# Expert 0 multiplied ahead of the norm's factor, the first tile's operations in another order, and a semaphore for each image's products

### What does this kernel compute?

```python
# L0, L1: the mixture (8 experts, top 2, hidden size 1024)
x_pool = x.mean(axis=(2, 3))
x_norm = (x_pool - mu) / jnp.sqrt(var + EPS) * gamma + beta
logits = x_norm @ wg.T + bg
top_vals, top_idx = jax.lax.top_k(logits, TOP_K)
gate_w = jax.nn.softmax(top_vals, axis=-1)
...
h = jax.nn.silu(jnp.einsum('bd,ehd->beh', x_norm, w1) + b1)
expert_out = jnp.einsum('beh,edh->bed', h, w2) + b2
return x + ffn_out[:, :, None, None]
# L2 (batch norm; L3 is the same with group norms over 32 groups)
out = jax.nn.relu(bn(conv(x, conv1_w), bn1_g, bn1_b, bn1_m, bn1_v))
om = conv(out, off_w, pad=1, bias=off_b)
off_x, off_y, m = (om[:, 0:9], om[:, 9:18], om[:, 18:27])
mask = jax.nn.sigmoid(m)
out = deform_conv3x3(out, off_x, off_y, mask, conv2_w)
out = jax.nn.relu(bn(out, bn2_g, bn2_b, bn2_m, bn2_v))
out = bn(conv(out, conv3_w), bn3_g, bn3_b, bn3_m, bn3_v)
return jax.nn.relu(out + x)
```

### Which lines change?

Expert 0's first product in each mixture takes the centred mean times gamma, ahead of the norm's factor, with beta as column 129; VectorE multiplies the result by the factor afterwards, and ScalarE applies SiLU with a bias from that column. Expert 1's first product is issued ahead of expert 0's second one. Most of the `keep_warm` matmuls around the norm are gone, and the last raw convolution is split around the variance product. In the bottlenecks' first tile the operations of TensorE, ScalarE and VectorE stand in another order. The semaphore `g_ready` becomes one for each image, and in 24 steps image 1 is copied ahead of image 0. Declarations of semaphores and the constant table's added column (EPS * PIX * PIX) are left out here.

```diff
         gate7 = in_st(B)
+        b1x = in_st(HT)
+        xg = [v[:, 0:KD * (B + 1)].rearrange("p (k b) -> p k b", k=KD) for v in (xc2[:], sq[:])]
+        XG_BANKS = ((0, 0, 3), (1, 3, 6), (6, 6, HT))
...
+            po.wait_ge(ld_cst, 16)
+            for l in range(NL):
+                po.tensor_copy(xg[l][:, :, B:B + 1], gb[:, l, 1, :].unsqueeze(2)).then_inc(beta_in, 1)
             l5, l6 = TILES - 3, TILES - 2
             for t in range(l6):
...
             def mixture(l):
-                act.wait_ge(ve_ready, l + 1)
-                step(act.activation(rs[:, 3, :], rs[:, 0, :], ACT.Ln))
+                act.wait_ge(xc_ready, l + 1)
+                act.activation(xg[l][:, 1, 0:B], xc[:, 1, :], ACT.Copy, scale=gb[:, l, 0, 1:2]).then_inc(xg_ready, 1)
+                act.wait_ge(ln_var, l + 1)
+                act.activation(rs[:, 3, :], bank[7][:, 0:B], ACT.Ln, bias=cst[:, C_EPSX:C_EPSX + 1]).then_inc(log_ready, 1)
+                act.wait_ge(log_ready, l + 1)
                 act.activation(rs[:, 1, :], rs[:, 3, :], ACT.Exp, scale=-0.5).then_inc(sd_ready, 1)
+                act.wait_ge(xr_ready, l + 1)
+                act.activation(xn[:, 1, :], xc[:, 1, :], ACT.Identity, bias=gb[:, l, 1, 1:2],
+                               scale=gb[:, l, 0, 1:2]).then_inc(xn_ready, 1)
                 if l == 0:
                     raw_evac(TILES - 1)
                 act.wait_ge(negmax_ready, l + 1)
                 act.activation(gate[:, 1, :], gate[:, 0, :], ACT.Exp, bias=gcol[:, 0:1]).then_inc(exp_ready, 1)
                 table("silu_and_others")
-                for e in range(E):
+                for i, (_, lo, hi) in enumerate(XG_BANKS):
+                    act.wait_ge(zr_ready, 3 * l + i + 1)
+                    for ht in range(lo, hi):
+                        ins = act.activation(h_t[:, 0, ht, :], h_t[:, 0, ht, :], ACT.Silu, bias=b1x[:, ht:ht + 1])
+                        if ht % 4 == 3:
+                            ins.then_inc(z_free, 1)
+                for e in range(1, E):
                     g = l * E + e
                     if g >= 2:
                         act.wait_ge(y_done, g - 1)
...
-                for h in range(2):
+                for h in range(2 if w > 0 else 1):
                     ins = act.activation(om_sb[:, w % 2, h], bank[b + h][:, 0:P], ACT.Identity,
                                          bias=offb[:, VISITS[w][0], h:h + 1])
...
-                act.activation(g_sb[:, n % 2, i], pair((3, 6)[i])[:, :, 0:GW], ACT.Copy).then_inc(g_ready, 1)
+                act.activation(g_sb[:, n % 2, i], pair((3, 6)[i])[:, :, 0:GW], ACT.Copy).then_inc(g_ready[i], 1)
             def o2_free(n):
...
             out1_relu(0)
             out1_relu(1)
             om_evac(0, 0)
-            evac_g(0, 0)
             om_copy(0)
             mask_exp(0)
-            evac_g(0, 1)
+            evac_g(0, 0)
             first_abs_of(FIRST, first_d, first_abs)
             first_hat_of(FIRST, first_abs, first_hat)
+            evac_g(0, 1)
+            first_abs_of(REST, d_ready, abs_ready)
             om_evac(1)
-            first_abs_of(REST, d_ready, abs_ready)
-            om_copy(1)
             first_hat_of(REST, abs_ready, hat_ready)
-            mask_exp(1)
             act.wait_ge(t_done, 1)
             evac_s(0)
+            evac_g(1, 0)
+            om_copy(1)
+            evac_g(1, 1)
+            mask_exp(1)
             for n in range(STEPS):
                 v, q = n // QUADS, n % QUADS
                 a1, a2, a3 = (tile_of(v - i, 0) for i in (1, 2, 3))
...
                 if n + 1 < STEPS:
                     evac_s(n + 1)
-                    evac_g(n + 1, 0)
-                    evac_g(n + 1, 1)
+                if 0 < n < STEPS - 1:
+                    for i in (1, 0) if u1 is not None and q >= 2 or a1 is not None and q == 3 else (0, 1):
+                        evac_g(n + 1, i)
                 if n % 2 == 0 and 2 + n // 2 < TILES:
                     out1_relu(2 + n // 2)
                 if q == 0:
...
-                keep_warm(5, 4)
+                if l == 0:
+                    pe.wait_ge(raw_ready, TILES - 4)
+                    first_conv(3, 0, TILES - 1, [0])
+                else:
+                    keep_warm(5, 4)
                 pe.wait_ge(ln_sq, l + 1)
                 for k in range(KD):
                     ins = mm(bank[7][:, 0:B], lnw, xn[:, k, :], start=k == 0, stop=k == KD - 1)
                 ins.then_inc(ln_var, 1)
                 if l == 0:
-                    raw_conv(TILES - 1)
-                    keep_warm(5, 6)
-                else:
-                    keep_warm(5, 14)
-                if l == 0:
-                    pe.wait_ge(ld_cst, 16)
-                pe.wait_ge(xn_ready, l + 1)
+                    first_conv(3, 0, TILES - 1, [1]).then_inc(raw_done, 1)
+                def first_expert():
+                    g = l * E
+                    pe.wait_ge(beta_in, NL)
+                    pe.wait_ge(xg_ready, 2 * (l + 1))
+                    pe.wait_ge(ld_w1[g % SLOTS], 16 * (g // SLOTS + 1))
+                    if l == 0:
+                        pe.wait_ge(raw_ready, TILES - 2)
+                    else:
+                        pe.wait_ge(z_free, 2 * (g - 2) + 2)
+                    for b, lo, hi in XG_BANKS:
+                        for ht in range(lo, hi):
+                            c = (ht - lo) * (B + 1)
+                            for k in range(KD):
+                                ins = mm(bank[b][:, c:c + B + 1], w1r[g % SLOTS][:, k, ht * P:(ht + 1) * P],
+                                         xg[l][:, k, :], start=k == 0, stop=k == KD - 1)
+                        ins.then_inc(zx_done if lo == 0 else z_done, 1)
                 def first_weights(e, b):
                     g = l * E + e
                     if b == 0:
                         pe.wait_ge(ld_w1[g % SLOTS], 16 * (g // SLOTS + 1))
                     if g < 2:
-                        pe.wait_ge(raw_ready, TILES)
+                        pe.wait_ge(raw_ready, TILES - 1 + b)
                     else:
                         pe.wait_ge(z_free, 2 * (g - 2) + b + 1)
                     for q in range(4):
...
                                      start=False, stop=ht == HT - 1)
                     ins.then_inc(y_done, 1)
+                first_expert()
+                pe.wait_ge(xn_ready, 2 * (l + 1))
+                for k in range(KD):
+                    ins = mm(bank[7][:, D:D + E], xn[:, k, :], wg[:, l, k, :], start=k == 0, stop=k == KD - 1)
+                ins.then_inc(logits_done, 1)
+                first_weights(1, 0)
+                first_weights(1, 1)
                 for e in range(E - 1):
-                    first_weights(e, 0)
-                    if e == 0:
-                        for k in range(KD):
-                            ins = mm(bank[6][:, 0:E], xn[:, k, :], wg[:, l, k, :], start=k == 0, stop=k == KD - 1)
-                        ins.then_inc(logits_done, 1)
-                    first_weights(e, 1)
+                    if e > 1:
+                        first_weights(e, 0)
+                        first_weights(e, 1)
                     second_weights(e)
                     if e == 0:
...
+                    if w == 0 and h == 1:
+                        pe.wait_ge(first_om, 1)
                     ins = pe.transpose(bank[2][:, S_OM + h * P:S_OM + (h + 1) * P], om_sb[:, w % 2, h], ident)
                 ins.then_inc(om_t_done, 1)
...
+            def products(n, images=(0, 1)):
                 (l, t), q = VISITS[n // QUADS], n % QUADS
                 if q == 0:
                     pe.wait_ge((LA, LB)[l].out1_ready, t + 1)
-                for i in range(2):
+                for i in images:
                     if n > 0:
-                        pe.wait_ge(g_ready, 2 * n - 1 + i)
+                        pe.wait_ge(g_ready[i], n)
                     if i == 0:
                         if n > 0:
...
                 pe.wait_ge(s_ready, n + 1)
-                pe.wait_ge(g_ready, 2 * n + 2)
+                for i in range(2):
+                    pe.wait_ge(g_ready[i], n + 1)
                 for i in range(2):
                     c = (2 * q + i) * PIX
...
             pe.wait_ge(c1f_ready, 1)
             off_conv(0, 0)
-            products(0)
+            products(0, [0])
             om_turn(0)
-            pe.wait_ge(g_ready, 1)
+            products(0, [1])
+            pe.wait_ge(g_ready[0], 1)
             off_conv(1)
-            keep_warm(5, 5)
+            keep_warm(5, 3)
+            turn(0)
             pe.wait_ge(om_t_ready, 1)
+            turn_ninth(0)
+            products(1)
+            pe.wait_ge(s_ready, 1)
             om_turn(1)
-            turn(0)
-            pe.wait_ge(om_t_ready, 2)
-            turn_ninth(0)
-            keep_warm(5, 6)
             for n in range(STEPS):
                 v, q = n // QUADS, n % QUADS
                 a1, a2 = tile_of(v - 1, 0), tile_of(v - 2, 0)
...
```

(63 more changed lines are left out.)

### Where does the old version spend its time?

One profiled execution on the slowest core, in us unless ns is written; L12 is line 12 of the kernel. 1 busy time (PEld: TensorE's weight loads), 2 busy tenths in 40 slices (PEclk: granted clock), 3 DMA queues, 4 the chain that ended last, 5 costly groups with the idle time before them and its releaser, 6 DMA issues. The chain is left out here.

```text
span 550.8 us, 17976 instructions
## 1 busy us (share of the span) xinstructions
PE 495.4 (90%) x7888; PEld 370.5 (67%) x7888; DVE 343.8 (62%) x545; ACT 353.5 (64%) x658; POOL 27.5 (5%) x49
## 2 busy tenths in 40 slices
PE   3789999899999999999999999998889989989880
PEld 1279999899997766666756666567566666665560
DVE  4840002310027577767677666667869998999896
ACT  1233332333337888877887878868768778788666
POOL 0000000000000000000000000000010301203340
PEclk9999999999999999999999999999999999999995
DMA  8999987367000000000000000000000102112025
GB/s 338 415 420 386 334 317 302 143 228 316 1 1 4 4 3 2 2 4 1 4 2 2 4 2 2 2 3 4 1 4 2 62 20 77 42 40 79 26 91 190
DMA packets 12267, 53.45 MB, mean 97 GB/s; under 512 B 1176, under 2 KB 1432, under 8 KB 8096
## 3 DMA queue, kind: packets, MB, share of 16 engines
q1 hardware_dynamic: 12048, 52.19, 24.6%
q10 hardware_dynamic: 144, 0.13, 0.1%
HBM read 43.93 MB, written 8.39 MB: 95 GB/s over the span
## 5 line engine op out<-in xcount | busy, mean ns | idle before, releaser
L940 PEld LDWEIGHTS psum<-s_src,g_sb 128*64 128x64 f32 x2560 | 79.8, 138 | 31.8 <-issue 22.9
L1215 DVE TENSOR_TENSOR st<-arena 128x576 f32<-128x576 f32 x128 | 90.8, 751 | 0.8
L940 PE MATMUL psum<-s_src,g_sb 128*64 128x64 f32 x2560 | 88.7, 224 | 0.0
L917 PE MATMUL psum<-c2w,out 64*64 64x320 f32 x1024 | 85.1, 442 | 0.7 <-DVE arena L1296 0.7
L509 ACT ACTIVATE g_sb<-psum 128x640 f32<-128x640 f32 x128 | 83.3, 708 | 0.7 <-PE psum L917 0.6
L423 ACT ACTIVATE s_src<-psum,cst 128x128 f32<-128x128 f32 x128 | 36.4, 370 | 68.6 <-PE psum L778 68.5
L501 ACT ACTIVATE s_src<-psum 128x1152 f32<-128x1152 f32 x64 | 72.0, 1125 | 11.8 <-PE psum L896 11.8
L891 PEld LDWEIGHTS psum<-cst,st 128*128 128x128 f32 x512 | 55.0, 141 | 29.5 <-issue 23.3
L891 PE MATMUL psum<-cst,st 128*128 128x128 f32 x512 | 70.3, 280 | 3.6 <-issue 2.2
L778 PE MATMUL psum<-st,arena 128*128 128x128 f32 x512 | 60.5, 276 | 0.2 <-issue 0.2
L778 PEld LDWEIGHTS psum<-st,arena 128*128 128x128 f32 x512 | 59.4, 192 | 1.4 <-issue 0.5
(11 more groups left out here) (155 smaller groups left out, 614.8 us busy)
## 6 DMA issues: line engine op xcount, KB each, us to landing
arena<-in_w SPq DMA_DIRECT2D x32, 1024.0 KB, 7.7
x<-in_x SPq DMA_DIRECT2D x16, 512.0 KB, 10.3
out_y<-x SPq DMA_DIRECT2D x15, 512.0 KB, 3.1
c2w<-in_c2w SPq DMA_DIRECT2D x1, 640.0 KB
cst<-in_consts SPq DMA_DIRECT2D x1, 546.5 KB, 15.9
out_y<-x SPq DMA_DIRECT2D x2, 256.0 KB, 2.6
offw<-in_offw SPq DMA_DIRECT2D x2, 144.0 KB
c3w<-in_c3w SPq DMA_DIRECT2D x2, 128.0 KB
```

The costliest lines, as they stand in the source:

```text
L917: ins = mm(bank[(3, 6)[i] + h][tap * CB:(tap + 1) * CB, 0:GW], out1[r, c:c + PIX], c2w[r, l, tap, :], start=True, stop=True)
L940: ins = mm(bank[5][h * CB:(h + 1) * CB, c:c + PIX], g_sb[:, n % 2, i, h, j * CB:(j + 1) * CB], s_src[:, n % 2, chunk, i * PIX:(i + 1) * PI ...
L1215: dv.tensor_tensor(st[:, 2 * (n % 2) + h, :].rearrange("p (k a b) -> p k a b", k=TAPS, a=IMG_H), spread(hats[:, w % 4, h, q, 1], 3, full), ...
```

### What were the times without the change?

| what | value |
| --- | --- |
| time, median of 3 (lowest to highest) | 551.44 us (550.7 to 552.12) |
| time of the profiled execution | 552.86 us |
| its span | 550.8 us |
| mean granted TensorE clock | 0.989 |
| TensorE matmuls busy | 495.4 us (90%) |
| VectorE busy | 343.8 us (62%) |
| ScalarE busy | 353.5 us (64%) |
| GpSimd busy | 27.5 us (5%) |

### Did it help?

The edit saved 2.8% of the run time.

The changed kernel takes 536.73 us (median of 4, 535.61 to 537.18), beside 551.78 us for the kernel before in the same comparison (550.7 to 552.49, 4 runs): a ratio of 0.9722, 95% interval 0.9708 to 0.9736. That is 15.05 us faster; 10.4 us were forecast, and the time lies 0.8 us under the range. The span of the profiled execution fell from 550.8 to 534.1 us, by 16.7 us. That is more than the 15.05 us of the medians, because the profiled execution of the kernel before took 552.86 us, 1.1 us above its median, and the time outside the span is 2.0 us in it and 2.6 us in the changed kernel. What follows from the traces adds up to the 16.7 us.

The account below looks back on a forecast made before the run. TensorE was taken to bound the kernel nearly everywhere (495.4 of 550.8 us busy). 551.44 - 8.3 (mixtures) - 0.3 (first tile) - 2.0 (steady steps) = 540.8; forecast 541.0 us, 8 times in 10 between 537.5 and 545.0.

Parts of the forecast that it names:

- The mixtures: Both layers' mixtures: padding and waits for ScalarE's table load and SiLU close, 4.5 us in layer 1, 3.8 in layer 0.
- A deduction of 0.35 us in each layer: Mixtures: 0.35 us of the gain comes back as wider products and later logits, leaving 4.5 us in layer 1.
- all of it stays: Behind the mixtures: weights came in time before and TensorE limits until the last expert, so the 8.3 us stay.
- The first tile: Bottlenecks' first tile: step 0's sums start some 1.3 us sooner, but VectorE and ScalarE pieces still wait; 0.3 us gained.
- The steady steps: Convolution 3 and the offset convolution: 2 us of 7.9 gained, as the sums then wait for the same ScalarE copies.
- The way to slower: Swapped steps' sums held 0.35 us each (8.4 us), expert gap half filled (4), first tile loses 0.9: 556.7 us; slower 0.02.
- its small part: First tile, within the slower case: the offset convolution waits for a later copy and loses 0.9 us.

### Why was the prediction wrong?

The direction was right, with the size too small: 10.4 us forecast, 15.05 us measured. The misses went both ways: some 7 us more than forecast in the steady steps, 0.8 us more in the mixtures, and 2.8 us less in the first tile. That the time came as near to the range as 0.8 us is therefore partly luck.

The main cause of the measured outcome is two gains of about equal size: 9.1 us inside the mixtures, where TensorE no longer waits for the norm and for SiLU, and 9.2 us between step 0 and step 63 of the bottlenecks, where it no longer waits for ScalarE to copy both images' products out of PSUM: such waits fell from 13.9 to 2.3 us, and with the copies' semaphores and order alone the lead grew by 8.6 us over the same steps. About 2.5 us is lost between the two. 9.68 us at the mixtures' end (with 0.54 us from an earlier start), less 2.52, plus 9.16, plus 0.43 us behind step 63 are the 16.7 us by which the spans of the two traces differ; the medians of the times differ by 15.05 us.

The mixtures. Forecast 8.3 us, found 9.1. The mechanism was right in each part: the first product starts behind the variance product, and expert 1's first product covers SiLU. A deduction of 0.35 us in each layer for wider products and later logits was too much: 32 matmuls of 129 columns took 3.74 us, those of 128 columns 3.73 or 3.74 us in the kernel before. That all of it stays, however, was not right: with this part alone the mixtures ended 9.0 us sooner, but the kernel took 547.43 us, only 4.7 us less.

The first tile. Forecast 0.3 us to the good; found 2.5 us lost up to step 0. The step that failed is that only waits between engines were counted. The first offset convolution stood still for 2.10 us although no other engine held it, where TensorE's program goes from one fetched piece of 256 instructions to the next, and the granted clock fell to its 1.2 GHz level behind that (the half clock: 0.50 from 160 to 162 us), which cost the second one 1.0 us. With 24 matmuls whose result is not read added far ahead (96 instructions), in the input's waiting time, both were gone and step 0 came 3.3 us earlier; with 64, which is one whole piece more, the stretch was back (1.82 us). The new order itself was worth about what was forecast for it: 0.5 us at step 0, both with the first tile's order alone and in the changed kernel with the 24 matmuls. That the first tile's order alone left the time as it was (552.18 us beside 552.09) is the half clock again: its third offset convolution took 3.79 us instead of 2.05 behind a wait of 2.2 us.

The steady steps. This is the step that took the total out of the range. The prediction counted 2 us of 7.9, since "the sums then wait for the same copies". Twice wrong. First, the sum left out convolution 1, which waited for the same copies: 5.0 us in 8 waits, hidden in the page in a row of 17.4 us idle that names the input's transfers (12.4 us) as the main releaser. What remained of that row, 5.0 us, was the missing term. Second, the sums wait for nothing more: in both traces their matmuls have 0.0 us of idle time before them, and their weight loads wait for ScalarE's weights for the same 5.4 us. As I read it, a copy deferred by one place, 0.7 us, is still in time because a convolution of 1.1 us or more and the next turns lie in between. With a semaphore for each image and the swapped order of the two copies alone the kernel took 543.35 us, 8.7 us less; with the semaphores but the old order 551.24 us, 0.9 us less. The order of the two copies is therefore what pays. What did come back was of another kind: with both alone, 13.3 us of waits for copies went and TensorE's waits for VectorE grew by 3.3 us (9.6 to 12.8).

The way to slower (swapped copies hold the sums by 0.35 us in 24 steps; the code swaps them in 21) did not occur. Of its small part, the offset convolution that waits for a later copy in the first tile, the longer wait was seen (1.5 us in the changed kernel, 0.9 before), but the copy was not late: it came 7.0 us sooner than before, and TensorE came to it sooner still.

The three parts alone add up to 4.7 + 8.7 - 0.1 = 13.3 us, and together they gave 15.05. The traces show one difference of that size: the half clock in the third offset convolution cost the first tile's order 1.7 us when it stood alone and did not come at that place in the changed kernel, where the wait ahead of it is 1.5 us, with a semaphore for each image, and not 2.2. But the changed kernel has a half clock of its own (1.0 us), and TensorE's stretches without releaser (idle time that no other engine ended) differ from kernel to kernel (2.4 us before, 4.4 in the changed one, 5.6 with the mixtures alone), so how the 1.7 us are made up was not separated.

### What carries over to other kernels?

Before estimating what a wait is worth, list the waits of the limiting engine by what ended them, over all lines: a row of the page names only its largest releaser, and what is left of its idle time can be the largest term. Where two copies free different buffers, signal them apart and copy first the one that the next work on the limiting engine needs; the signal alone gave 0.9 us here, and with the order it gave 8.7. And when a change shifts the program of an engine that issues very short instructions, compare the stretches with no releaser in the two traces before blaming the new order, and count the engine's instructions up to each: stretches that lie whole multiples of 256 apart, as all 33 did here to within one, are waits for the program and move when instructions are added or taken out ahead of them. Removing one such stretch by padding did not pay here (536.13 us beside 536.73), as others took its place.

### What did the runs show of the hardware?

The offset convolution issues 144 matmuls and as many weight loads in 2.05 us. In the changed kernel and in the six other variants some of the offset convolutions showed stretches without a releaser in front of their matmuls, of up to 2.1 us; the kernel before had none there, and its two stretches (0.51 and 1.69 us) stood before weight turns. All 33 stretches of more than 0.2 us in the eight traces lie at one place of a period of 256 recorded instructions of TensorE (remainder 193 or 194). The first one of the changed kernel (2.10 us, after matmul 133 of the first offset convolution) was there with the mixtures alone (1.86 us) and with 256 instructions more ahead (1.82 us), and not with 96 more. With 256 more the later ones were there too: both kernels stand still in the fourth, ninth and fourteenth offset convolution after matmul 143, 128 and 122.

The traces count 63 packets of instructions with 1.03 MB in queue 8, 16 KB each, and 64 with 256 instructions more, so the queue is TensorE's and a packet holds 256 of its instructions. TensorE went on 1.2 to 1.6 us after the end of the boundary's packet in all 33 stretches, and at no boundary sooner than 1.2 us after it (497 in the eight traces, the first of each left out). The window from 156 to 158 us of the changed kernel shows no transfer because it counts one by its start: the packet there began at 155.08 us and took 1.44 us. What passes between the end of the packet and the first matmul behind it is not seen.

In the changed kernel the stretch of 2.10 us was also followed by the half clock: 1.0 us more in the second offset convolution. With the mixtures alone (1.86 us) and with 256 more (1.82 us) it was not, as the granted clock stayed at 1.00 there. A wait for another engine was followed by it in the same way: with the first tile's order alone TensorE waited 2.17 us for ScalarE, and the convolution behind that took 3.79 us instead of 2.05. That the idle time made the clock fall is inferred from this order of events. Of the four executions of the changed kernel three had a mean granted clock of 0.985 to 0.987 and took 536.68 to 537.18 us, and one had 0.991 and took 535.61 us, so the half clock may not come in every execution; only the trace of one was kept.

The Trainium skill, "Runtime: NRT & Kernel Launch", section "Instruction fetch mechanics", states that an engine's program is refilled in blocks of 16 KiB or 256 instructions, and that the cost of crossing a boundary is mostly hidden. The packets of 16 KB and the period of 256 instructions agree. The cost was hidden at most boundaries, but not at 33 of 497, where it came to as much as 2.10 us.

A wait can also hide such a stretch. With the semaphores alone the offset convolution's wait for ScalarE fell by 3.3 us (3.9 to 0.6), and two stretches of 0.35 and 0.17 us stood inside convolutions whose wait had become 0.6 us shorter. At the same boundaries the kernel before shows none.
